# The last batch of an eight-core attention block cut by query tile: six parts in place of four groups of heads

### Which function is being tuned?

```python
x  = layernorm(x_in)                       # 32 batches, 256 tokens, 128 channels, float32
xn = layernorm(x) * g1 + l1
q, k, v = split(xn @ in_proj_w.T + in_proj_b)        # 16 heads of 8 channels
s  = q @ k.T / sqrt(8) + relative_position_and_causal_mask
o  = softmax(s) @ v
x1 = x + o @ out_w.T + out_b
xm = layernorm(x1) * g2 + l2
s  = x1 + relu(xm @ w1.T + b1) @ w2.T + b2           # hidden layer of 512
xr, xk = token mixes of x with its shift by one token
gate = silu(sigmoid(xr @ W_r.T) * (relu(xk @ W_k.T)**2 @ W_v.T))
out  = x_in + s * gate
```

### Which lines change?

The four steps of the last batch become six parts of two exponentiated units each: four parts hold the second query tile (256 keys) of one group of four heads, then two parts hold the first query tile (128 keys) of two groups. Three buffers of 1,024 columns, in the same SBUF space, replace two of 1,536 for the scores of these parts. The weighted sums, the attention projection, the norm, the MLP and the output of the last batch are taken per query tile, the second tile ahead of the first, in PSUM banks of their own. The MLP, gate and finish of the batches before are placed anew between the parts. The four matmuls that filled a wait of TensorE (`keep_warm(HOLD_PRODUCTS)`) go, and VectorE no longer subtracts the maxima of one head in step 12 (it now does so for one head of the last part).

```diff
+PARTS = 6
+PART_UNITS = 2
+QUERY_ORDER = (1, 0)
 SQUARE = 32
 TURN_LAG = 1
 VALUE_LAG = 2
-CHAIN = 5
...
...
+            return [(b, s - first_step(b)) for b in range(LAST) if -2 <= s - first_step(b) <= 1]
+        def part_tiles(m):
+            if m < GROUPS:
+                return [(m, 1, slice(0, SEQ))]
+            first = 2 * (m - GROUPS)
+            return [(first + w, 0, slice(w * TILE, (w + 1) * TILE)) for w in range(2)]
+        def part_score(m):
+            flat = score[:].rearrange("p a g s -> p (a g s)")
+            size = GROUP * SEQ
+            return flat[:, m % 3 * size:(m % 3 + 1) * size].rearrange("p (g s) -> p g s", g=GROUP)
+        def part_prob(m, i):
+            n = PART_UNITS * m + i
+            return prob[:, n // UNITS, n % UNITS]
+        def part_rel(grp, j, t):
+            return relA[:, GROUP * grp + j, SEQ - (t + 1) * TILE:SEQ]
...
-        LAST_MIDDLE_BANK = ["psS3", "psB1"]
-        LAST_UP_BANK = [("psS0", "psS1"), ("psS2", "psB0")]
-        LAST_DOWN_BANK = ["psQ", "psS3"]
+        TILE_ATTEND_BANK = {1: "psS0", 0: "psS3"}
+        TILE_MIDDLE_BANK = {1: "psS0", 0: "psQ"}
+        TILE_UP_BANK = {1: ("psB0", "psB1"), 0: ("psS2", "psS0")}
+        TILE_DOWN_BANK = {1: "psS1", 0: "psS3"}
...
-                if s in (5, 9, 13):
+                if s in (5, 9):
                     residual(s // GROUPS - 1)
+            part_less_max(0)
+            without_down(1)
+            finish(0)
+            part_less_max(1)
+            residual(LATE)
+            part_less_max(2)
+            finish(1)
+            part_less_max(3)
             power2(LATE)
             norm2(LATE)
+            part_less_max(4)
             residual(LAST)
+            part_less_max(5)
             without_down(LATE)
-            power2(LAST)
-            pool.wait_ge(s_xh2, LAST + TT)
+            for k, t in enumerate(QUERY_ORDER):
+                tile_power(k, t)
...
+            def part_less_max(m, j):
+                act.wait_ge(s_pmax, GROUP * m + j + 1)
+                for grp, t, keys in part_tiles(m):
+                    rows = part_score(m)[:, j, keys]
+                    n = head_index(grp, j)
+                    ins = nc.scalar.activation(rows, rows, ACT.Identity, scale=-1.0, bias=negmax[:, n, t:t + 1])
+                ins.then_inc(s_pless23, 1)
+            def part_exponentiate(m, i):
+                act.wait_ge(s_pturned, PART_UNITS * m + i + 1)
+                act.wait_ge(s_pv, (WHOLE_GROUPS - HELD + (PART_UNITS * m + i) // UNITS) // 2 + 1)
+                nc.scalar.activation(part_prob(m, i), bank[f"psB{i}"][:], ACT.Exp).then_inc(s_pprob, 1)
...
+                less_max(s, 3, s_less3)
                 if s % 2 == 1:
                     exponentiate(g, 2)
-            for i in range(UNITS):
-                exponentiate(ALL_GROUPS - 1, i)
+            g = WHOLE_GROUPS - 1
+            tanh_r(1)
+            take_middle(1)
+            exponentiate(g, 0)
+            exponentiate(g, 1)
+            part_less_max(0, 2)
+            hidden(1, 0)
+            exponentiate(g, 2)
+            part_less_max(0, 3)
+            hidden(1, 1)
+            for m in range(1, PARTS - 1):
+                part_exponentiate(m - 1, 0)
+                part_exponentiate(m - 1, 1)
+                part_less_max(m, 2)
+                part_less_max(m, 3)
+                if m == 2:
+                    tanh_y(1)
+            m = PARTS - 1
+            part_exponentiate(m - 1, 0)
+            part_exponentiate(m - 1, 1)
+            part_less_max(m, 2)
             take_middle(LATE)
+            part_exponentiate(m, 0)
+            part_exponentiate(m, 1)
             hidden(LATE, 0)
             hidden(LATE, 1)
-            act.wait_ge(s_upps, 2 * LAST)
-            for t in range(TT):
-                act.wait_ge(s_x2Tps, LAST + t + 1)
-                nc.scalar.activation(xmT[:, t * TILE:(t + 1) * TILE], bank[LAST_MIDDLE_BANK[t]][:, 0:TILE], ACT.Identity,
-                                     scale=col(C_G2), bias=col(C_L2)).then_inc(s_xmT, 1)
-            act.wait_ge(s_dnps, LAST)
-            for t in range(TT):
-                act.wait_ge(s_upps, 2 * LAST + 2 * t + 1)
-                for k in range(2):
-                    ins = nc.scalar.activation(hT[:, k, t * TILE:(t + 1) * TILE],
-                                               bank[LAST_UP_BANK[t][0]][:, k * TILE:(k + 1) * TILE], ACT.Relu,
-                                               bias=col(C_B1 + k))
-                ins.then_inc(s_h, 1)
+            for k, t in enumerate(QUERY_ORDER):
+                tile_middle(k, t)
+                tile_hidden(k, t)
...
+            def part_row_max(m, j):
+                if m == 0:
+                    dve.wait_ge(s_turned, UNITS * (WHOLE_GROUPS - 1))
+                elif m < 3:
+                    dve.wait_ge(s_turned, UNITS * WHOLE_GROUPS)
+                else:
+                    dve.wait_ge(s_pturned, PART_UNITS * (m - 2))
+                dve.wait_ge(s_part, GROUP * m + j + 1)
+                for grp, t, keys in part_tiles(m):
+                    ins = nc.vector.tensor_tensor_reduce(
+                        out=part_score(m)[:, j, keys], in0=bank[f"psS{j}"][:, keys], in1=part_rel(grp, j, t),
+                        scale=-1.0, scalar=-MASKED, op0=ALU.add, op1=ALU.min,
+                        accum_out=negmax[:, head_index(grp, j), t:t + 1])
+                ins.then_inc(s_pmax, 1)
...
+            def tile_heads(k, t):
+                blocks = slice(t * TILE // SQUARE, (t + 1) * TILE // SQUARE)
+                dve.wait_ge(s_tpv, 2 * k + 2)
+                nc.vector.transpose(heads[:, k].rearrange("p n i g w -> p (n i g w)"),
+                                    bank["psQ"][:, 0:SEQ]).then_inc(s_theads, 1)
+                dve.wait_ge(s_theads, k + 1)
+                nc.vector.reciprocal(rsum[:, k], heads[:, k, :, 1, :, 0]).then_inc(s_trsum, 1)
+                dve.wait_ge(s_trsum, k + 1)
+                nc.vector.tensor_tensor(
+                    on[:, blocks].rearrange("p n u g w -> p (n u) g w"), heads[:, k, :, 0],
+                    rsum[:, k].unsqueeze(3).to_broadcast([128, SEQ // SQUARE, 2, HEAD_DIM]), ALU.mult).then_inc(s_ton, 1)
+                dve.wait_ge(s_ton, k + 1)
+                dve.wait_ge(s_attps, LAST)
+                nc.vector.transpose(onT[:, t * TILE:(t + 1) * TILE],
+                                    on[:, blocks].rearrange("p n u g w -> p (n u g w)")).then_inc(s_tonT, 1)
+            def tile_stats(k, t):
+                dve.wait_ge(s_tatt, k + 1)
+                dve.wait_ge(s_xb, BATCHES)
+                dve.wait_ge(s_x1b, LAST - 1)
+                nc.vector.tensor_tensor(x1[:, LAST % 2, t], bank[TILE_ATTEND_BANK[t]][:, 0:EMB], xb[:, t],
+                                        ALU.add).then_inc(s_tx1, 1)
+                dve.wait_ge(s_tx1, k + 1)
+                nc.vector.bn_stats(stats2[:, t], x1[:, LAST % 2, t]).then_inc(s_tst, 1)
+                dve.wait_ge(s_xh2, LAST)
+                dve.wait_ge(s_tst, k + 1)
+                nc.vector.bn_aggr(mv2[:, t], stats2[:, t]).then_inc(s_tmv, 1)
+                dve.wait_ge(s_tmv, k + 1)
+                nc.vector.tensor_scalar(lnb[:, 0, t:t + 1], mv2[:, t, 1:2], EPS, None, ALU.add).then_inc(s_tvar, 1)
...
+                if m == 0:
                     product(1)
-                if s == 15:
+                if m == 1:
+                    turn_heads(LATE, 1)
+                    normalise(LATE, 1)
+                    turn_back(LATE)
+                    gate_down(1)
+                if m == 3:
+                    middle_stats(LATE)
+                if m == 4:
                     gates(1)
-            turn_heads(LAST, 1)
-            normalise(LAST, 1)
-            turn_back(LAST)
-            middle_stats(LAST)
-            last_norm2()
+            part_less_max(PARTS - 1, 3)
+            tile_heads(0, QUERY_ORDER[0])
+            tile_stats(0, QUERY_ORDER[0])
+            tile_heads(1, QUERY_ORDER[1])
+            tile_norm(0, QUERY_ORDER[0])
+            tile_stats(1, QUERY_ORDER[1])
             gate_down(LATE)
-            dve.wait_ge(s_dnps, LAST)
...
+            def part_scores(m):
+                if m == 0:
+                    pe.wait_ge(s_q, BATCHES)
+                    pe.wait_ge(s_km, BATCHES)
+                for grp, t, cols in part_tiles(m):
+                    for j in range(GROUP):
+                        rows = slice(ROWS * j, ROWS * (j + 1))
+                        if cols.start == 0 and m == PARTS - 1 and j == 3:
+                            ps = claim("psS3", (s_pagain3, 1))
+                        elif cols.start == 0:
+                            ps = claim(f"psS{j}", (s_pmax, GROUP * m + j + 1))
+                        else:
+                            ps = bank[f"psS{j}"]
+                        ins = nc.tensor.matmul(ps[:, cols], qT[rows, LAST, t * TILE:(t + 1) * TILE],
```

(201 more changed lines are left out.)

97 lines of the change are left out of this document (42 added, 55 removed).

### Where does the old version spend its time?

The page is one execution under the profiler, slowest core; times in us unless marked ns, Lnnn a source line. Parts: engine busy times, 40 slices in busy tenths (PEclk is TensorE's granted clock), DMA queues, the critical chain, the costliest instruction groups (busy, mean ns, idle before and its releaser), DMA issues.

```text
span 100.5 us, 2787 instructions; the slowest of 8 cores (99.2 to 100.5 us)
## 1 busy us (share of the span) xinstructions
PE 90.4 (90%) x933; PEld 67.3 (67%) x933; DVE 76.9 (76%) x383; ACT 65.8 (65%) x149; POOL 66.9 (67%) x93
## 2 busy tenths in 40 slices
PE   5977897979999997998999999999999996999790
PEld 2334584756777776866765896889688654687680
DVE  4475959898896849998999799995886698066261
ACT  5023874999886938568997694579572996650520
POOL 7749867799341936997797098939770968922820
PEclk9999999999999999999999999999999999999999
DMA  2988995000000000000000000000020010000011
GB/s 59 145 157 279 303 355 207 22 0 0 0 10 0 0 0 10 0 0 0 3 7 0 0 0 10 0 0 0 3 55 0 0 55 0 7 3 0 0 52 52
DMA packets 3214, 4.51 MB, mean 45 GB/s; under 512 B 256, under 2 KB 2432, under 8 KB 3200
## 3 DMA queue, kind: packets, MB, share of 16 engines
q1 hardware_dynamic: 3200, 4.34, 15.7%
HBM read 3.81 MB, written 0.52 MB: 43 GB/s over the span
## 4 chain that ended last, share of the span: by engine, by line
PE 65%; DMA 10%; ACT 8%; DVE 7%; issue 4%; SPq 3%; DVEq 0%; ACTq 0%
PE psB L880 19%; DMA relA<-in_rel_qk 10%; PE psQ L1010 10%; PE psP L1049 6%; PE psS L968 5%; PE psS L971 5%; DVE score L694 5%; ACT prob L516 3%; ACT score L508 2%; PE psS L1040 2%; SPq L268 2%; PE psP L1040 2%; PE psQ L1040 2%; PE psP L931 2%; PE psS L1064 2%
## 5 line engine op out<-in xcount | busy, mean ns | idle before, releaser
L694 DVE CUSTOM_DVE_ANT_0 score<-psS,relA 128x128 f32<-128x128 f32 (+1 forms) x128 | 36.8, 352 | 7.1 <-PE psS L971 6.1
L344 POOL TENSOR_TENSOR score<-negmax,score 128x256 f32<-128x256 f32 (+2 forms) x34 | 26.1, 789 | 19.6 <-DVE negmax L694 19.6
L516 ACT ACTIVATE prob<-psB 128x512 f32<-128x512 f32 x48 | 27.4, 598 | 11.2 <-PE psB L880 11.0
L880 PE MATMUL psB<-cst,score 128*128 128x128 f32 x192 | 28.0, 280 | 2.2 <-ACT prob L516 1.9
L880 PEld LDWEIGHTS psB<-cst,score 128*128 128x128 f32 x192 | 20.7, 141 | 10.5 <-issue 6.0
L508 ACT ACTIVATE score<-score,negmax 128x128 f32<-128x128 f32 (+1 forms) x54 | 21.0, 453 | 3.6 <-DVE negmax L694 3.6
L968 PE MATMUL psS<-kM,qT 32*128 32x128 f32 x128 | 10.8, 321 | 2.0 <-DVE score L706 0.8
L1010 PE MATMUL psQ<-prob,vst 128*32 128x256 f32 (+1 forms) x256 | 12.1, 329 | 0.0
L971 PE MATMUL psS<-kM,qT 32*128 32x256 f32 x128 | 11.2, 384 | 0.0
L968 PEld LDWEIGHTS psS<-kM,qT 32*128 32x128 f32 x128 | 6.9, 183 | 6.1 <-issue 1.8
L694 DVE DVE_READ_ACCUMULATOR2_ANT negmax<- 128x1 f32 x128 | 10.5, 82 | 0.0
(11 more groups left out here) (129 smaller groups left out, 142.8 us busy)
## 6 DMA issues: line engine op xcount, KB each, us to landing
relA<-in_rel_qk SPq DMA_DIRECT2D x4, 512.0 KB, 10.3
cst<-in_consts SPq DMA_DIRECT2D x1, 704.0 KB, 10.4
xin<-in_x SPq DMA_DIRECT2D x4, 128.0 KB, 6.5
out<-yo SPq DMA_DIRECT2D x3, 128.0 KB, 1.9
cst<-in_consts SPq DMA_DIRECT2D x1, 256.0 KB, 9.7
cst<-in_consts SPq DMA_DIRECT2D x1, 200.5 KB, 4.5
out<-yo SPq DMA_DIRECT2D x2, 64.0 KB, 1.6
```

The costliest lines, as they stand in the source:

```text
L344: ins = nc.gpsimd.tensor_tensor(rows, top, rows, ALU.subtract)
L516: nc.scalar.activation(prob[:, g % HELD, i], bank[f"psB{i % 2}"][:], ACT.Exp).then_inc(s_prob, 1)
L694: ins = nc.vector.tensor_tensor_reduce(out=score[:, g % 2, j, keys], in0=bank[f"psS{j}"][:, keys], in1=relA[:, n % HEADS, SEQ - (t + 1) * ...
L880: return nc.tensor.transpose(dst, src, ident)
```

### What were the times without the change?

| what | value |
|---|---|
| time, median of 3 runs | 101.83 us (101.72 to 102.94) |
| the profiled execution: time, span | 102.31 us, 100.5 us |
| spans of the eight cores | 99.2 to 100.5 us |
| TensorE matmul busy | 90.4 us, 90% |
| VectorE busy | 76.9 us, 76% |
| ScalarE busy | 65.8 us, 65% |
| GpSimd busy | 66.9 us, 67% |
| granted TensorE clock | 0.996 to 1.000 |
| transposes of scores (L880) | 28.0 us of TensorE in 192 records |
| weighted sums (L1010) | 12.1 us of TensorE in 256 records |

### What was expected?

It took TensorE to bound the kernel where the change acts. Gains of 0.9, 1.5 and 0.7 us, less 1.0, 0.5 and 0.7 of new waits of the first tile's MLP, gave 0.9 us gained: 100.9 us, range 99.4 to 102.3.

### Faster or slower?

The kernel now needs 2.4% more time.

The changed kernel takes 104.31 us (median; 104.01 to 105.27) against 101.95 us of the kernel before in the same comparison: a ratio of 1.0237, with a 95% interval of 1.0177 to 1.0297. It is slower by 2.4%.

What follows compares the result with a forecast made beforehand.

Steps and rivals of the forecast that it cites:

- TensorE bounds the stretch: Last batch, first scores to last MLP matmuls: TensorE seldom idle; waits with nothing beside them 2.5 to 3 us, filling included.
- the parts' order might make it wait for the part before: Strongest way to slower: TensorE waits for row maxima and subtraction, 0.6 us in five parts, 103.0 us; over 2% slower: 0.08.
- the 0.5 us: Six parts shorter than a step: round from transpose over exponentiation and subtraction may stand open a part or two, 0.5 us lost.
- The filling matmuls go, 0.9 us gained: Chain that ends the kernel: removing the filling matmuls during the last batch's norm gains 0.9 us.
- The overlap of the two tiles' norms: Last batch: second tile's norm and MLP run beside the first tile's; 0.7 us gained from overlap in the norms.
- the waits saved on the closing chain: Chain that ends the kernel: the change removes about 1.5 us of TensorE's waits.
- The weighted sums in smaller records: Last batch: 32 records per pair of groups become 48 of 128 columns, 0.041 us each; 1.0 us added for two pairs.

### Why was the prediction wrong?

The main cause of the 2.4% is the clock. The new order makes TensorE nearly idle for a microsecond between the scores of the last of the six parts (part 5) and the transposes of the part before (part 4). On five of the eight cores of the profiled execution its granted clock falls to 0.50 for some 3.4 us behind it. A core at full clock takes 33.4 us from the first scores of the last batch to its last matmuls, a core that loses it 34.9 to 35.0 us: 1.5 us more. The time is that of the slowest of eight, so one such core is enough. Each of the three executions that make the ratio had three to five cores with a mean clock under 0.99, 12 of 24 in all; where in the program they lost it is known for the profiled one alone. The kernel before had 11 of 144 in 18 later executions.

Two runs took the fall away. With the wait filled by six idle matmuls the clock held on all eight cores of the profiled execution and the time went from 1.0237 to 1.0117 of the kernel before, though the batch then took 34.0 us. With GpSimd's order changed so that the wait shrank, and nothing put in, it went to 1.0052 with a batch of 33.1 us. The longer batch alone costs an estimated 1.2% and 0.3% there (1.2 and 0.3 us of 102 us), and both figures lie within the measured intervals (1.0048 to 1.0185 and 1.0009 to 1.0095).

The second cause is smaller. At full clock the last batch takes 33.4 us where it took 32.8 us: 0.6 us more, where 0.9 us less was forecast. Clock and order together are 1.5 + 0.6 = 2.1 us of the 2.4 us measured. The rest is not shown. One part of it may be chance: the slowest core in two of the three executions has a mean of 0.967, and in the profiled one that core had also lost its clock before 20 us, which put its last batch 1.5 to 2.0 us behind those of the other seven. Such an early loss comes without the change too: with only the filling matmuls taken out of the kernel before, one core had 0.87 and 0.62 in the first and second 10 us.

Point by point:

- That TensorE bounds the stretch, and that its waits are what can be won, was right. That the parts' order might make it wait for the part before was named as the way to a slower kernel, at 0.6 us in each of five parts, 103.0 us; put into its own sum in place of the 0.5 us, these 3.0 us give 103.4. The mechanism was there, but in one place: 2.1 us between the last scores and the transposes of part 4, about 0.2 us or less at the parts ahead of it. The sum carried 0.5 us for it. That is the mis-sized term, and its cause was not read from the order of the other engines: GpSimd had the norm of batch 2 (0.88 us) ahead of the subtraction, and the subtraction took 1.70 us beside a VectorE product that began just ahead of it, 1.18 us without it. With the norm put behind the subtraction 1.1 of the 2.1 us went.
- What such a wait does to the clock was left out altogether. The kernel before held 1.00 in every stretch from 60 us on, its longest wait there being 0.69 us, and the prediction took that for given in an order with other waits. No term and no rival priced it. Without it the time would be an estimated 102.6 us (101.95 us and the 0.6 us of the batch), just over the range's end of 102.3 us; the clock makes it 104.31 us.
- "The filling matmuls go, 0.9 us gained" was wrong. They occupied a wait for the norm and weren't in its way: the kernel before without them took 0.9968 of its time (0.9930 to 1.0006), and its last batch was 0.1 us shorter.
- The overlap of the two tiles' norms (0.7 us) and the waits saved on the closing chain (1.5 us) didn't come. The recorded waits of TensorE in the last batch were 0.69, 0.25 and 0.53 us before, 1.5 us in all, so that the term took every one of them for gone; after the change there were three others, of 1.03, 0.56 and 0.70 us. From the end of the last weighted sum to the end of the last matmuls the kernel took 9.95 us before and 8.75 us after, at full clock. But 1.18 us of TensorE work, two hidden-layer products and the second tile's projection, had moved ahead of that sum; 9.95 - 1.18 is 8.77. The tail won nothing besides: the first tile, now last, still goes through all its steps one behind the other, with waits of 0.56 us for its turned heads and 0.70 us for the input of its hidden layer.
- The weighted sums in smaller records were priced at 1.0 us more. They cost 0.15: 32 records of 128 columns take 1.01 us from start to start (0.032 us each), three such groups 3.03 us, against 2 x 1.44 us. The 0.041 us each had been taken from the scores, another kind of matmul, and the 1.51 us of the kernel before was a duration and not a distance from start to start. This error was on the safe side; without it the forecast would have been still further off.

That subtraction and gate product hold each other up, and that the one that starts first keeps its time, is read from three pairs. The product began 0.03 us ahead of the subtraction and took 0.69 us, the subtraction 1.70. With the norm moved the subtraction began 0.67 us ahead and took 1.19 us, the product 1.06. Where the product was put behind the last row maxima it took 1.24 us, beside another GpSimd instruction. The Trainium skill (SBUF — State Buffer, "SBUF: two separate sides") says that a VectorE instruction with two inputs in SBUF and a GpSimd instruction that reads SBUF exclude each other from a shared pair of ports, and that the one that starts first has it to its end; the trace agrees with these durations. Moving the product brought nothing all the same (33.5 against 33.1 us for the batch).

Left open: what the remaining 0.3 us at full clock, with the norm out of the way, are made of, and whether three filling matmuls always keep the clock. With three the batch took 33.4 us on every core of the profiled execution, but the time came to 1.0121 of the kernel before with an interval of 1.0041 to 1.0201.

### What carries over to other kernels?

When a change reorders engines, list for each new stage what stands ahead of the releasing instruction on every other engine, GpSimd above all; a norm of 0.88 us put in front of a subtraction had a large part in the longest wait of this last batch. On eight cores, read the clock core by core and the length of the stage on full-clock cores apart from the others: the two causes here, 0.6 and 1.5 us, can't be told apart in the time, and a clock lost early in the program looks the same in a core's mean. Before counting a removed filling instruction as a gain, look at whether the instruction behind it was waiting anyway.

### What did the runs show of the hardware?

- A wait of 1.0 us of TensorE, with a thin stretch of scores ahead of it (16 records in 1.71 us, where the same work took 0.73 us a part earlier), was followed by half clock for 3.4 us on five of eight cores of one execution. The same kernel's three other cores had the same wait and kept full clock. With the thin stretch as it was and no wait behind it, the clock stayed at 1.00 on all eight cores. The Trainium skill (TensorE: Matmul & The Clock Gate, "What's actually happening") says that the window in which the gate judges activity runs free, without regard to where the kernel starts; the trace fits that, as equal waits (0.96 to 1.03 us) end differently from core to core, but it doesn't show the window.
- Not every wait costs the clock: in the kernel before, without its filling matmuls, TensorE was busy for 1.42 of 2.00 us and then 1.55 of 2.00 us, with a wait of 0.58 us, and the clock stayed at 1.00.
- Six matmuls of an idle tile, about 0.22 us each, were enough to keep it at 1.00 across the wait on all eight cores of one execution.
